# Attention outputs of pairs 0 to 2: float16 parts made in query-by-channel form and turned by DMA transposes, not by TensorE

## What was changed

For pairs 0 to 2 of each layer the transposes on TensorE and the reads of their banks are gone. ScalarE rounds a half of `o_pair` to float16 in `o_rows[:, 0]`, VectorE subtracts for the low part in `o_rows[:, 1]`, and SyncE turns both by a DMA transpose, 128x512 float16 each, into `o_hi` and `o_lo`: 24 transposes in all. `o_rows` holds one half, so the next rounding waits for the transpose of the high part before it, and the next subtraction for that of the low part. In layer 1 VectorE first adds the bias of v, now along the free dimension and loaded as rows. The rounding stands one slot behind the former turn. The held products wait for all transposes of the layer. `proj_in` moves into `y`. Pair 3 keeps its two turns on TensorE.

```diff
@@ -107,6 +107,7 @@
     w_qkv = [nc.dram_tensor(f"w_qkv{n}", (PAIRS, CT, P, PW), F32, kind="ExternalInput").ap() for n in range(LAYERS)]
     w_proj = [nc.dram_tensor(f"w_proj{n}", (C, C), F32, kind="ExternalInput").ap() for n in range(LAYERS)]
     params_dram = nc.dram_tensor("channel_params", (P, 8 * CT), F32, kind="ExternalInput").ap()
+    v_bias_dram = nc.dram_tensor("v_bias_rows", (P, C - P), F32, kind="ExternalInput").ap()
     out = nc.dram_tensor("out", (C, N), F32, kind="ExternalOutput").ap()
 
 
@@ -118,8 +119,6 @@
                 items += [("qk", L, p + 1, k) for k in range(4)]
             else:
                 items += [("v", L, p, 1)]
-            if p:
-                items += [("turn", L, p - 1, half) for half in range(NH)]
             if p < PAIRS - 1:
                 items += [("v", L, p + 1, half) for half in range(2 if p < PAIRS - 2 else 1)]
         items += [("turn", L, PAIRS - 1, half) for half in range(NH)]
@@ -185,10 +184,6 @@
                 products[QK_FIRST[p] + n].append((("qk", p + 1, n // 3), 4 * (n % 3), 4 * (n % 3) + 4))
                 if n % 3 == 2:
                     evict[QK_FIRST[p] + n + 1].append(("qk", p + 1, n // 3))
-        if p:
-            for half, t in enumerate(TURN_SLOTS[p]):
-                evict[t + 1].append(("turn", p - 1, half))
-
         def deal(its, size, first, last):
 
             pieces = [(it, k) for it in its for k in range(size)]
@@ -254,7 +249,6 @@
         w_hi = sb("w_hi", [P, CT, 4 * C], F16)
         w_lo = sb("w_lo", [P, CT, 4 * C], F16)
         w_in = sb("w_in", [P, 2, CT, PW], F32)
-        proj_in = sb("proj_in", [P, CT // 2, C], F32)
 
         x_f32 = sb("x_f32", [P, CT, N], F32)
         x_hi = sb("x_hi", [P, CT, N], F16)
@@ -273,6 +267,8 @@
         h_f32 = xy = p_f32
         assert (RING, 2 * COLS) == (CT, N)
         o_pair = sb("o_pair", [P, MT, P], F32)
+        o_rows = sb("o_rows", [P, 2, QT, P], F16)
+        v_bias = sb("v_bias", [P, PAIRS - 1, P], F32)
         o_hi = sb("o_hi", [P, CT, N], F16)
         o_lo = sb("o_lo", [P, CT, N], F16)
 
@@ -280,6 +276,7 @@
         open_whole = {it: o_hi_f32[:, n * COLS:(n + 1) * COLS] for n, it in enumerate((Q0, Q1, K0, K1))}
         open_whole["v"] = o_lo_f32[:, 0:COLS]
         y = sb("y", [P, CT, N], F32)
+        proj_in = y[:, CT - 1, :].rearrange("p (k n) -> p k n", k=CT // 2)
 
         rows_ident = sb("rows_ident", [P, MT + P], F32)
         row_max, ident, full_rows = rows_ident[:, 0:MT], rows_ident[:, MT:MT + P], rows_ident[:, 0:P]
@@ -351,6 +348,9 @@
         norm_ready = sem("norm_ready")
 
         out_ready, stored = sem("out_ready"), sem("stored")
+        v_bias_loaded, o_biased = sem("v_bias_loaded"), sem("o_biased")
+        rows_high, rows_low = sem("rows_high"), sem("rows_low")
+        turned_high, turned_low = sem("turned_high"), sem("turned_low")
 
         block = ctx.enter_context(nc.Block())
 
@@ -455,6 +455,15 @@
                     (copy_k if what == K1 else copy_q)(L, 0, h)
                 place_shift(L, 0, 0, 0)
                 place_shift(L, 0, 0, 1)
+
+            def turn_rows(L, p, half):
+
+                n = L * (PAIRS - 1) * NH + p * NH + half
+                for part, (rounded, target, done) in enumerate(((rows_high, o_hi, turned_high),
+                                                                (rows_low, o_lo, turned_low))):
+                    sp.wait_ge(rounded, n + 1)
+                    sp.dma_start_transpose(target[:, p, half_cols(half)].rearrange("c (t q) -> c t q", t=QT),
+                                           o_rows[:, part, :, :].rearrange("q t c -> q (t c)")).then_inc(done, 16)
 
             def load_x(k, nh):
                 sp.dma_start(x_f32[:, k, half_cols(nh)], x[nh, k]).then_inc(x_loaded[nh][k], 16)
@@ -483,6 +492,9 @@
                         sp.wait_ge(g_high, HIGHS[("qk", L, p + 1, 3)] + 1)
                         for h in range(2):
                             copy_k(L, p + 1, h)
+                    if p:
+                        for half in range(NH):
+                            turn_rows(L, p - 1, half)
                     if L == 0 and p == 0:
                         load_next(0, (QKV, 0, 0))
                         load_next(1, (QKV, 0, 1))
@@ -501,6 +513,7 @@
             for k in range(CT):
                 load_x(k, 1)
             sp.dma_start(params[:, :], params_dram).then_inc(params_loaded, 16)
+            sp.dma_start(v_bias[:, :, :].rearrange("p a c -> p (a c)"), v_bias_dram).then_inc(v_bias_loaded, 16)
             for p in range(1, PAIRS):
                 sp.dma_start(stage(0, p), w_qkv[0][p].rearrange("k p n -> p k n"))\
                     .then_inc(pair_loaded[p - 1], 16)
@@ -861,8 +874,6 @@
                             if m == ("max", p + 1, 0, 0, 1):
                                 pe.wait_ge(*free(("qk", L, p + 1, 3)))
                             maximum(of_layer(L, m))
-                        if p and t in TURN_SLOTS[p]:
-                            turn(L, p - 1, TURN_SLOTS[p].index(t))
                         if p == PAIRS - 1 and t == LATE_TURN_SLOT:
                             turn(L, p, 0)
                         for it, k0, k1 in side[t]:
@@ -873,7 +884,9 @@
                             if it[0] == "held":
                                 if it[1:] == HELD[0] and k0 == 0:
                                     pe.wait_ge(w_low, W_DONE[(PROJ, L), CT - 1])
-                                    pe.wait_ge(*free(("turn", L, PAIRS - 2, 1)))
+                                    pe.wait_ge(*free(("v", L, PAIRS - 1, 1)))
+                                    pe.wait_ge(turned_high, 16 * (L + 1) * (PAIRS - 1) * NH)
+                                    pe.wait_ge(turned_low, 16 * (L + 1) * (PAIRS - 1) * NH)
                                     pe.wait_ge(max_read, MAX_INDEX[("shift", L, PAIRS - 1, 1, 0)] + 1)
                                 project(L, it[1], it[2], k0, k1)
                                 continue
@@ -1041,9 +1054,24 @@
                             later_weights(*WEIGHTS[L, p, t])
                         if L == 0 and p == X_SUM_PAIR and t in X_SQUARE_SLOTS:
                             squares_of_x(X_SQUARE_SLOTS[t])
+                        if p and t - 1 in TURN_SLOTS[p]:
+                            round_rows(L, p - 1, TURN_SLOTS[p].index(t - 1))
                         if L and p == X1_BIAS_PAIR and t in X1_BIAS_SLOTS:
                             add_bias(X1_BIAS_SLOTS[t])
                         exps(L, p * SLOTS + t)
+
+            def round_rows(L, p, half):
+
+                n = L * (PAIRS - 1) * NH + p * NH + half
+                if L:
+                    act.wait_ge(o_biased, p * NH + half + 1)
+                else:
+                    act.wait_ge(o_read, L * UNITS + 4 * p + 3 + half)
+                if n:
+                    act.wait_ge(turned_high, 16 * n)
+                    act.wait_ge(rows_low, n)
+                act.activation(o_rows[:, 0, :, :], o_pair[:, half * QT:(half + 1) * QT, :], ACT.Copy)\
+                    .then_inc(rows_high, 1)
 
             def add_bias(k):
 
@@ -1096,7 +1124,7 @@
                 x_round(k, 0)
                 if (k, 0) in H_BY_ACT:
                     normalise(k, 0)
-            act.wait_ge(params_ready, 1)
+            act.wait_ge(params_ready, 2)
             open_layer(1)
             attend(1)
             close(1)
@@ -1165,15 +1193,29 @@
 
                 h, nh, U, p = (u // 2) % 2, u % 2, L * UNITS + u, u // 4
                 dve.wait_ge(o_made, U + 1)
-                if u % 4 == 0 and U:
-
-                    dve.wait_ge(g_made, INDEX[("turn", L, p - 1, 1) if p else ("turn", L - 1, PAIRS - 1, 1)] + 1)
+                if u % 4 == 0 and L and not p:
+                    dve.wait_ge(g_made, INDEX[("turn", L - 1, PAIRS - 1, 1)] + 1)
                 o = sums_bank(u)[:, 0:QT * (HALF + 1)].rearrange("p (q d) -> p q d", d=HALF + 1)
                 dve.reciprocal(recip[:, u % 2, :], o[:, :, HALF]).then_inc(o_recip, 1)
                 dve.wait_ge(o_recip, U + 1)
                 dve.tensor_tensor(o_pair[:, nh * QT:(nh + 1) * QT, own(h)], o[:, :, 0:HALF],
                                   recip[:, u % 2, :].unsqueeze(2).to_broadcast([P, QT, HALF]), ALU.mult)\
                     .then_inc(o_read, 1)
+
+            def bias_rows(p, half):
+                dve.wait_ge(params_ready, 2)
+                dve.wait_ge(o_read, UNITS + 4 * p + 3 + half)
+                rows = o_pair[:, half * QT:(half + 1) * QT, :]
+                dve.tensor_tensor(rows, rows, v_bias[:, p, :].unsqueeze(1).to_broadcast([P, QT, P]), ALU.add)\
+                    .then_inc(o_biased, 1)
+
+            def low_rows(L, p, half):
+                n = L * (PAIRS - 1) * NH + p * NH + half
+                dve.wait_ge(rows_high, n + 1)
+                if n:
+                    dve.wait_ge(turned_low, 16 * n)
```

(9 more changed lines are left out.)

## The computation

```python
def _L0_conv_ref(x, w_qkv, w_proj, gamma, beta):          # B, C, H, W = 8, 512, 32, 32; 8 heads of 64
    qkv = jnp.einsum('oc,bcn->bon', w_qkv, x.reshape(B, C, N)).reshape(B, 3, nh, hd, N)
    q, k, v = (qkv[:, 0], qkv[:, 1], qkv[:, 2])
    attn = jax.nn.softmax(jnp.einsum('bhdn,bhdm->bhnm', q, k) * scale, axis=-1)
    out = jnp.einsum('bhnm,bhdm->bhdn', attn, v).reshape(B, C, N)
    out = jnp.einsum('oc,bcn->bon', w_proj, out)
    return group_norm(out, gamma, beta) + x

def _L1_conv_ref(x, norm_w, norm_b, qkv_w, qkv_b, proj_w, proj_b):
    h = group_norm(x, norm_w, norm_b)
    qkv = conv1x1(h, qkv_w, qkv_b)                         # a bias on q, k and v
    q, k, v = jnp.split(qkv, 3, axis=1)
    attn = jax.nn.softmax(jnp.einsum('bhci,bhcj->bhij', q, k) * scale, axis=-1)
    h = jnp.einsum('bhij,bhcj->bhci', attn, v).reshape(B, C, H, W)
    return x + conv1x1(h, proj_w, proj_b)

x = _L0_conv_ref(x, ...)
return _L1_conv_ref(x, ...)
```

## Where the time went without the edit

| | |
|---|---|
| median of 3 runs | 486.44 us (486.35 to 488.47) |
| profiled execution: span of the slowest core | 484.7 us (cores 483.2 to 484.7) |
| granted TensorE clock | 1.000 on every core |
| TensorE matmuls busy | 464.9 us, 96% |
| TensorE weight loads busy | 287.2 us, 59% |
| ScalarE busy | 385.2 us, 79% |
| GpSimd busy | 327.7 us, 68% |
| VectorE busy | 319.5 us, 66% |
| chain that ended last | PE 75%, ACT 9%, issue 5%, DVE 5%, DMA 3% |

### Profiler output for the unedited kernel

How to read it: one execution, slowest core, us unless ns; L and a number is a source line. 1 busy time by engine, 2 the same in 40 slices (tenths; PEclk the granted TensorE clock), 3 DMA queues, 4 the chain that set the end, 5 groups by cost and what they waited for, 6 DMA issues and landing times.

```text
span 484.7 us, 15013 instructions; the slowest of 8 cores (483.2 to 484.7 us)
## 1 busy us (share of the span) xinstructions
PE 464.9 (96%) x5387; PEld 287.2 (59%) x5387; DVE 319.5 (66%) x602; ACT 385.2 (79%) x722; POOL 327.7 (68%) x296
## 2 busy tenths in 40 slices
PE   7999999999999999999989899999999999999997
PEld 4353666567655666556565346665577566675564
DVE  3888685787569857824586876957674688573034
ACT  4957788899888998996649677988988889979830
POOL 7655688668966897993015665884688658979910
PEclk9999999999999999999999999999999999999999
DMA  7910150010000500200000100200100002000004
GB/s 212 287 26 0 32 145 3 23 24 3 3 4 22 131 2 4 67 2 3 1 1 2 44 1 23 68 3 12 35 3 2 2 24 68 2 4 2 1 24 151
DMA packets 10839, 17.78 MB, mean 37 GB/s; under 512 B 1424, under 2 KB 5776, under 8 KB 10768
## 3 DMA queue, kind: packets, MB, share of 16 engines
q1 hardware_dynamic: 10768, 16.83, 12.4%
HBM read 10.50 MB, written 2.10 MB: 26 GB/s over the span
## 4 chain that ended last, share of the span: by engine, by line
PE 75%; ACT 9%; issue 5%; DVE 5%; DMA 3%; POOL 1%; SPq 1%; ACTq 0%; DVEq 0%; POOLq 0%
PE g_bank L645 19%; PE s_bank L723 10%; PE s_bank L724 9%; PE m_bank L663 7%; PE o_bank L742 5%; PE o_bank L743 5%; PE o_bank L744 5%; PE g_bank L678 3%; PE o_bank L663 3%; ACT p_hi L1028 3%; ACT p_f L1027 3%; PE s_bank L678 2%; DMA proj_in<-w_proj 2%; DMA x_f<-x 2%; PE m_bank L678 1%
## 5 line engine op out<-in xcount | busy, mean ns | idle before, releaser
L556 POOL TENSOR_TENSOR p_lo<-p_f,p_hi 128x512 f16<-128x512 f32 x252 | 293.9, 1185 | 89.0 <-ACT p_hi L1028 87.5
L1027 ACT ACTIVATE p_f<-s_bank 128x512 f32<-128x512 f32 x256 | 154.4, 603 | 44.2 <-PE s_bank L724 39.3
L1028 ACT ACTIVATE p_hi<-s_bank 128x512 f16<-128x512 f32 x256 | 154.5, 604 | 0.0
L1153 DVE TENSOR_REDUCE maxes<-m_bank 128x1 f32<-128x512 f32 x182 | 121.6, 686 | 34.1 <-PE m_bank L663 32.8
L723 PE MATMUL s_bank<-q_a,k_a 128*128 128x512 f16 x256 | 97.0, 379 | 7.2 <-ACT p_hi L1028 3.7
L742 PE MATMUL o_bank<-v,p_hi 128*128 128x65 f16 x960 | 99.4, 194 | 0.4 <-issue 0.2
L743 PE MATMUL o_bank<-v,p_hi 128*128 128x64 f16 x960 | 99.5, 193 | 0.0
L744 PE MATMUL o_bank<-v,p_lo 128*128 128x65 f16 x960 | 99.1, 193 | 0.0
L724 PE MATMUL s_bank<-q_b,k_b 128*128 128x512 f16 x256 | 96.8, 378 | 0.0
L742 PEld LDWEIGHTS o_bank<-v,p_hi 128*128 128x128 f16 x960 | 88.5, 97 | 8.8 <-issue 1.4
L743 PEld LDWEIGHTS o_bank<-v,p_hi 128*128 128x128 f16 x960 | 88.0, 99 | 7.4
(11 more groups left out here) (244 smaller groups left out, 745.4 us busy)
## 6 DMA issues: line engine op xcount, KB each, us to landing
w_in<-w_qkv SPq DMA_DIRECT2D x5, 768.0 KB, 7.5
x_f<-x SPq DMA_DIRECT2D x8, 256.0 KB, 7.9
proj_in<-w_proj SPq DMA_DIRECT2D x4, 512.0 KB, 6.5
k_b<-k_a SPq DMA_DIRECT2D x16, 128.0 KB, 2.3
q_a<-q_a SPq DMA_DIRECT2D x16, 128.0 KB, 2.3
out<-y SPq DMA_DIRECT2D x7, 256.0 KB, 2.5
y<-w_qkv SPq DMA_DIRECT2D x2, 768.0 KB, 12.7
w_in<-w_qkv SPq DMA_DIRECT2D x4, 192.0 KB, 4.8
```

What stands on the lines that cost most here:

```text
L556: pool.tensor_tensor(p_lo[:, u % 2, mt, :], p_f32[:, T // 2 % RING, half_cols(T % 2)], p_hi[:, u % 2, mt, :], ALU.subtract).then_inc(p_res ...
L1027: act.activation(p_f32[:, j % RING, half_cols(T % 2)], s[:, :], ACT.Exp, scale=EXP_SCALE)
L1028: act.activation(p_hi[:, u % 2, T % MT, :], s[:, :], ACT.Exp, scale=EXP_SCALE).then_inc(p_made, 1)
L1153: dve.tensor_reduce(maxes[:, h, mh, nt:nt + 1], m[:, :], AX.X, ALU.max).then_inc(max_read, 1)
```

## A guess before measuring

It took TensorE, ScalarE and GpSimd as nearly full, with ScalarE ending each slot and its stalls hardly ever made up. Terms: -5 + 8 + 3 + 1 = +7 us, giving 493.5 us, range 484 to 510 us.

## Timing with the edit

The edit cost 6.3% of the run time.

With the change the kernel takes 518.0 us against 487.5 us before on the same chip: 1.063 times as long, 95% interval 1.059 to 1.068. The forecast was 493.5 us with a range up to 510 us, so the direction was right and the size was not. (Executions in which some cores ran at a visibly lower clock than the others are left out of all ratios here.)

The account below looks back on a forecast made before the run.

Parts of the forecast that it names:

- the removed transposes give time back: Pairs 0 to 2: twelve groups of four float32 TensorE transposes, 0.44 us each on the chain, give back at most 5.3 us.
- pair 2 costs next to nothing: Pair 2: halves two slots apart, about 3 us, so waiting for the transpose adds about 0.5 us a layer, 1 us.
- ScalarE stands still for about 5 us per layer: Pair 3: second rounding waits for the first half's transpose, issued behind the shift row; 8 us over both layers after slack.
- 1 us of it is taken up by slack: Pair 3: some 1 us of ScalarE's stall of about 5 us is made up, once per layer.
- The held products add 1.5 us per layer: Three slots after pair 3's second rounding: held products wait for all transposes, perhaps 1.5 us per layer, 3 us.
- 11 us (8 + 3): Pair 3, both layers: 8 us for ScalarE's stall plus 3 us for the held products.
- the other side: Whole kernel: transposes land like plain copies, slack of score banks and TensorE absorbs most of the stall; 483 us, faster 0.16.

## Afterwards

### Why the prediction was wrong in size

The forecast was slower, +7 us in sum and at most 510 us; measured were +30.5 us. **The main cause: the transposes stand in SyncE's queue behind the shift row and the `k_b` copies and ahead of the weight loads, and three engines wait for what that queue delivers late.** In the changed kernel ScalarE waits 14.8 us for transposes, VectorE 14.1 and TensorE 3.8, some of it at the same time. With the same 24 DMA transposes and the same work on ScalarE and VectorE, only rounded and issued at other places, the kernel took 489.9 us instead of 518.0; with a second buffer and the places as they were it took 516.4. Two steps of the prediction failed: that the removed transposes give time back, and that pair 2 costs next to nothing; and it left out the clock. Point by point:

- *The removed TensorE transposes give back up to 5.3 us, as they stand on the chain of waits with 0.44 us per group.* This step failed. With three quarters of them left out of the old kernel the time moved by a factor of 0.9989 (0.9962 to 1.0015), at most 1.9 us where that sum gives 4.0. The chain named TensorE there, but ScalarE was full in the same stretches (14.92 us of 15.00 around the turns of pair 3), and its share did not shrink: a rounding takes 0.63 us where the eviction took 0.69. A chain names one of two engines that are level; it does not say that the other has slack.
- *In pair 3 ScalarE stands still for about 5 us per layer, since the transpose can leave only behind the shift row; 1 us of it is taken up by slack.* The wait is right: 4.90 and 5.11 us, and the transpose lands in 2.4 to 2.5 us, inside the estimate of 2.3 to 4. The slack did not show, as the sum below says.
- *The held products add 1.5 us per layer.* About right: they waited 1.92 and 1.93 us. The stall and this wait are one thing, though: with a second buffer the first vanished, the second grew to 6.2 and 6.7 us, and the kernel took 516.4 us.
- *Nothing was set down for the clock.* This was missed. TensorE stood idle for 5.1 us in pair 3 of layer 0, the granted clock fell from 1.00 to 0.50 and stayed there for about ten microseconds. With unneeded matmuls in the idle time the clock stayed at 1.00 there, the kernel took 512.3 to 514.7 us, and the stretches of pair 3 became 1.9 and 1.2 us shorter. So pair 3 adds up: predicted were 11 us (8 + 3), measured between landmarks 18.0; the four waits alone, 4.90 + 5.11 + 1.92 + 1.93, make 13.9 us, the clock 3.1, and 1 us is left without a cause.
- *Pair 2 costs 0.5 us per layer, since its halves lie two slots apart.* This term was mis-sized the most: 5.1 and 6.3 us. The sum asked only whether a transpose lands within two slots, and not when it can leave. In layer 0 it left 2.8 us after its rounding began, and ScalarE waited 2.85 us. And four transposes hold the queue for 5 us, so that the load of the projection weights left at 168.10 us instead of 160.65, and ScalarE waited for it as well, 2.69 us there and 3.21 us in layer 1. The clock fell in pair 2 as well, and what part of the 11.4 us that makes was not measured. The prediction took SyncE as the place where the transposes wait, and not as a queue that makes others wait.
- *Pair 3 against pair 2.* With pair 3 alone placed otherwise the kernel took 503.1 to 505.5 us: 14 us came back on the slowest core and 17 us on the median one, close to the 17.8 us that pair 3 had cost by the median of the cores. The rest of the way to 489.9 us, another 14 us, came with the new placement in pairs 1 and 2.

What came of the other side, an end at 483 us if transposes land as fast as plain copies and slack takes up the stall: they did land that fast, but the sum for pair 3 leaves no room for slack. The Trainium skill, "DMA: Bandwidth & Descriptors", section "Rules for kernel authors", advises to issue a DMA early and to wait on its semaphore late. The runs agree: with the transposes issued well ahead of what waits for them, landings of up to 9.6 us left 1.1 us of waits for them on TensorE.

Left open: why the well placed version is still 0.8% (0.5 to 1.1%) slower than the kernel before. VectorE has 8.8 us more work there (328.3 us busy against 319.5), of which 4.7 us are the six bias additions of layer 1, and the held products and projection weights wait 1.1 and 1.8 us. By the landmarks, medians of eight cores, 0.9 us was added between layer 1's first copies of q and pair 2, the stretch with bias additions, and 0.7 us in pair 3 of layer 1, while pair 2 of layer 1 became 0.5 us shorter. And in each execution compared the slowest core had a mean clock of 0.996 or 0.997; in the profiled one it lost 1.4 us or more to the others in the stretch where its clock fell (134.0 us against 132.4 to 132.6). None of these was tried by itself.

### What to carry to other kernels

Before work is moved from a busy engine to a DMA, write down the issuing queue in program order: what stands ahead of the new DMA and when it is released, how long each issue holds the queue, and which transfers now leave later. Before a removed instruction is counted as a gain, look at the busy time of the second engine in that very stretch; if it is full too, expect next to nothing, whatever the chain says. A stall of TensorE of some 5 us is to be priced with the half clock that followed it here, 1.2 to 1.9 us each. And before two kernels are compared in one stretch, look at that stretch on all eight cores: here the cores of one kernel lay 4 us apart in it.

### What the runs showed of the hardware that was not expected

- A DMA transpose of 128x512 float16 from SBUF to SBUF keeps SyncE's queue for 1.2 us (1.19 to 1.25 as a rule, 2.5 at most), a plain copy of 128 KB for about 0.6; at the median both land after 2.3 to 2.5 us.
- A transpose issued 1.5 us behind 1.28 MB of loads in the same queue landed after 7.2 us; the longest seen was 9.6 us, also behind two weight loads. Whether the order of the queue or the shared bandwidth delays it was not told apart.
- After a stall of TensorE of 5 us the granted clock was at 0.50 for some seven to ten microseconds on every core, and in pair 2 for some three to ten on most; in the kernel with the transposes placed otherwise it was at 1.00 from 100 us on, on seven of the eight cores.
- With the second buffer 14.8 us of waits vanished from ScalarE, those of the held products on TensorE grew from 3.8 to 12.9 us, and the time moved hardly at all.
